# Graph layer and mixture of experts on one core: expert rows fetched by a summed table, the edge look-up moved ahead, one-hot rows made tile by tile

### What is the reference?

```python
# graph layer: x is normalised first, T = 19 node types, 4 heads
K, Q, V = (typed_linear(x, W, b, node_type) for W, b in ((Wk, bk), (Wq, bq), (Wv, bv)))
e0, e1, e2 = (time_emb(edge_attr[:, n], w_time, b_time) for n in range(3))   # cos(log(t + 1) * w + b)
att, v = edge_msgs(K[row], Q[col], V[row], e1, e2)       # att = (k . sum over heads of q) / sqrt(DK)
att_i, v_i = edge_msgs(K[col], Q[row], V[col], e2, e1)
att, att_i = seg_softmax(att, col, n), seg_softmax(att_i, row, n)
agg = segment_sum([v * att, e0], col) + segment_sum([v_i * att_i, e0], row)
y = typed_linear(concat(agg, agg), Wa, ba, node_type) + x
x = x0 + layernorm(y) * gamma[node_type] + beta[node_type]
# experts: xt = layernorm(x)
probs = softmax(xt @ Wr + br);  top_p, top_idx = top_k(probs, 2)
xe = layernorm(xt) * ln_g[e] + ln_b[e]                    # for each expert e
y[e] = gelu(xe @ W1[e] + b1[e]) @ W2[e] + b2[e]           # 256 -> 1024 -> 256
x = x + sum over the two chosen of (top_p / sum of top_p) * y[chosen]
```

### What was edited?

Four places change. (1) Experts: the normalised tokens are stored in order in a DRAM table `tokens_dram`; PE sums, over the 50 one-hot selections of token copies, a table that holds for each row of the expert list the lane and the number of the copy that stands there; from it come `tok_row` and `row_to` for all 57 tiles at once. The expert loop gathers its rows by an indirect transfer on GpSimd. The scattered list, its zero fill and `find_rows` are gone. The second normalisation's statistics move to the end of the stage before, its application from VectorE to GpSimd. (2) Edge stage: PE's look-up of a group precedes the turning of later records, and ScalarE takes the first values before it copies them. (3) Sums: the one-hot matrix of a group is made tile by tile, each ahead of one addition. (4) Typed layer: `y_out` has four buffers in place of two.

```diff
...
     typed_out_dram = nc.dram_tensor("typed_out", (d.TT * P, D), F32).ap()
-    TW = D + 4
-    sorted_dram = nc.dram_tensor("tokens_by_expert", (d.XT * P, TW), F32).ap()
+    tokens_dram = nc.dram_tensor("tokens", (NPAD, D), F32).ap()
...
-                act.dma_start(sorted_dram.rearrange("(t p) c -> p t c", p=P), zeros[:].unsqueeze(1).broadcast_to([P, d.XT, TW])).then_inc(zeros_out, 16)
...
@@ edge stage, ScalarE
                         stage_row(a + 4)
                         stage_rec(a + 4)
+                    take_values(a, 0)
+                    if has(a, 4, NG):
                         copy_rt(a + 4)
-                    take_values(a, 0)
...
@@ edge stage, PE
                 def step(a):
+                    at = blocks_of(nc, PE, 0, a)
+                    for n in range(2):
+                        look_up(a, n, at)
                     if has(a, 4, NG):
                         turn_rec(a + 4)
                     if has(a, 3, NG):
                         multiply(a + 3)
-                    at = blocks_of(nc, PE, 0, a)
-                    for n in range(2):
-                        look_up(a, n, at)
...
@@ sums, VectorE and PE
-                        def place_rows(a):
+                        def place_row(a, g):
                             if a.c >= 2:
-                                dve.wait_ge(summed, a.t * G - G)
-                            dve.tensor_tensor(key_hot[:, a.slot(2)], lane[:, 0:P].unsqueeze(1).broadcast_to([P, G, P]),
-                                              rel[:, way, ds(a.t * G, G)].unsqueeze(2).broadcast_to([P, G, P]),
+                                dve.wait_ge(summed, a.t * G + g + 1 - 2 * G)
+                            dve.tensor_scalar(key_hot[:, a.slot(2), g, :], lane[:, 0:P], rel[:, way, ds(a.t * G + g, 1)], None,
                                               ALU.is_equal).then_inc(hot_ready, 1)
...
                         def step(a):
-                            if has(a, 1, NG):
-                                place_rows(a + 1)
                             at = blocks_of(nc, DVE, way, a)
                             for g in range(G):
+                                if has(a, 1, NG):
+                                    place_row(a + 1, g)
                                 add(a, g, at)
...
                         def total(a):
-                            pe.wait_ge(hot_ready, a.t + 1)
                             for g in range(G):
+                                pe.wait_ge(hot_ready, a.t * G + g + 1)
...
@@ typed layer
-            y_out = room[:, 10:12, :]
+            y_out = sbuf(ctx, "y_out_a", [P, 4, D])
...
-                    wait_slot(dve, y_stored[h], a, 2, 16)
+                    wait_slot(dve, y_stored[s], a, 4, 16)
...
+                dve.wait_ge(xf_ready, NB)
+                layer_norm_stats(dve, a_var, a_std, link, xn, 2 * parts + 1)
                 dve.wait_ge(logits_ready, NB)
...
@@ expert preparation: SyncE, GpSimd
                     sp.dma_start(w2[:].rearrange("p e f c -> p (e f) c"), W2.rearrange("e (f p) c -> p (e f) c", p=P)).then_inc(w2_in, 16)
+                    for n in range(parts):
+                        cut = slice(n * SL, n * SL + SL)
+                        sp.wait_ge(normed, (n + 1) * SL)
+                        sp.dma_start(tokens_dram.rearrange("(b p) c -> p b c", p=P)[:, cut, :], xn[:, cut, :]).then_inc(tok_out, 16)
                     sp.wait_ge(w2_in, 16)
+                    sp.wait_ge(tok_out, 16 * parts)
...
-                        for n in range(TOP):
-                            pool.indirect_dma_start(sorted_dram[:, :], bass.IndirectOffsetOnAxis(ap=place_st[:, s, n:n + 1], axis=0),
-                                                    tok_st[:, s, :], None).then_inc(tok_sent[s], 16)
...
+                    for b in range(NB):
+                        pool.tensor_scalar(xn[:, b, :], xn[:, b, :], mean[:, b:b + 1], rstd[:, b:b + 1], ALU.subtract,
+                                           ALU.mult).then_inc(normed, 1)
...
+                    pool.tensor_tensor(marked[:, :, 1, :], in_tile[:], copy_no[:].unsqueeze(2).broadcast_to([P, NC, XT]),
+                                       ALU.mult).then_inc(copy_marked, 1)
...
@@ expert preparation: VectorE
-                    layer_norm_stats(dve, f_var, f_std, link, xn, 1)
...
+                    dve.tensor_tensor(in_tile[:], lane[:, 0:XT].unsqueeze(1).broadcast_to([P, NC, XT]),
+                                      place_t[:].unsqueeze(2).broadcast_to([P, NC, XT]), ALU.is_equal).then_inc(tile_found, 1)
+                    for c in range(0, NC, PIECE):
+                        dve.tensor_tensor(at_lane[:, c:c + PIECE, :], lane[:, 0:P].unsqueeze(1).broadcast_to([P, PIECE, P]),
+                                          place_l[:, c:c + PIECE].unsqueeze(2).broadcast_to([P, PIECE, P]), ALU.is_equal).then_inc(lane_found, 1)
...
-                    def stage(a):
...
+                    link(dve.tensor_copy(lane_of[:], ps_list[:, 0:XT]))
+                    link(dve.scalar_tensor_tensor(number[:], ps_list[:, XT:2 * XT], float(P), lane_of[:], ALU.mult, ALU.add))
...
+                    act.activation(marked[:, :, 0, :], in_tile[:], ACT.Copy, scale=lane_no[:, 0:1]).then_inc(lane_marked, 1)
...
+                    for c in range(NC):
+                        if c % PIECE == 0:
+                            pe.wait_ge(lane_found, c // PIECE + 1)
+                        last = pe.matmul(ps_list[:, 0:2 * XT], at_lane[:, c, :], marked[:, c].rearrange("p k t -> p (k t)"),
+                                         start=(c == 0), stop=(c == NC - 1))
...
@@ expert loop
-                        sp.dma_start(tok[:, s, :], sorted_dram[ds(a.t * P, P), :]).then_inc(tok_in[s], 16)
...
+                    def fetch(a):
+                        s = a.slot(4)
+                        wait_done(pool, xe_ready, a, 4)
+                        pool.sem_inc(pool_turn, 1)
+                        pool.indirect_dma_start(tok[:, s, :], None, tokens_dram[:, :],
+                                                bass.IndirectOffsetOnAxis(ap=tok_row[:, a.t:a.t + 1], axis=0)).then_inc(tok_in[s], 16)
...
-                        find_rows(a)
...
```

More of the change, by code:

```diff
@@ L712, in gnn_ffn_kernel @@
             rec_st = sbuf(ctx, "rec_st", [P, 4, C, 8])
-            zeros = sbuf(ctx, "zeros_s", [P, TW])
+            zeros = sbuf(ctx, "zeros_s", [P, D])
             ps_c = psum(ctx, "ps_c", [P, 512])
@@ L739, in _ @@
                 sp.wait_ge(tab_out, 16 * 5)
-                sp.wait_ge(zeros_out, 32)
+                sp.wait_ge(zeros_out, 16)
             @block.gpsimd
@@ L1453, in step @@
                         def step(a):
-                            if has(a, 1, NG):
-                                place_rows(a + 1)
                             at = blocks_of(nc, DVE, way, a)
                             for g in range(G):
+                                if has(a, 1, NG):
+                                    place_row(a + 1, g)
                                 add(a, g, at)
-                        place_rows(At(0, 0))
+                        for g in range(G):
+                            place_row(At(0, 0), g)
                         walk(dve, NG, step)
@@ L1512, in gnn_ffn_kernel @@
             a_in = sems(*[f"a_in{n}" for n in range(4)])
-            y_stored = sems("ya_stored0", "ya_stored1")
+            y_stored = sems(*[f"ya_stored{n}" for n in range(4)])
             vec_in = sems(*[f"vec_in{n}" for n in range(parts)])
@@ L1529, in _ @@
                                                 bass.IndirectOffsetOnAxis(ap=type_i[:, b:b + 1], axis=0)).then_inc(vec_in[b // SL], 16)
-                pool.wait_ge(y_stored[0], 16 * (TT - TT // 2))
-                pool.wait_ge(y_stored[1], 16 * (TT // 2))
+                for s in range(4):
+                    pool.wait_ge(y_stored[s], 16 * len(range(s, TT, 4)))
                 pool.wait_ge(a_sent, 16 * NB)
@@ L1600, in _ @@
                         copy_turned(b)
+                act.wait_ge(a_var, 2 * parts + 1)
+                act.activation(rstd[:], tmp_b[:], ACT.Sqrt).then_inc(a_std, 1)
             @block.vector
@@ L1629, in add_bias @@
                     wait_done(dve, with_bias, a)
-                    dve.tensor_tensor(y_out[:, h, :], y_out[:, h, :], ps_o[:, h, 0:D], ALU.add).then_inc(y_copied, 1)
+                    dve.tensor_tensor(y_out[:, s, :], y_out[:, s, :], ps_o[:, h, 0:D], ALU.add).then_inc(y_copied, 1)
                 walk(dve, TT, add_bias)
@@ L1744, in gnn_ffn_kernel @@
             gate = sbuf(ffn, "gate", [P, TOP, NB])
-            place_i = sbuf(ffn, "place_i", [P, NB + 4, TOP], I32)
             expert_i = sbuf(ffn, "expert_i", [P, XT], I32)
-            expert_no = sbuf(ffn, "expert_no", [P, XT])
-            unused_row = sbuf(ffn, "unused_row", [P, XT])
+            tok_row = sbuf(ffn, "tok_row", [P, XT], I32)
+            row_to = sbuf(ffn, "row_to", [P, XT], I32)
```

(80 more changed lines are left out.)

44 lines of the change are left out of this document (13 added, 31 removed).

### Where does the old version spend its time?

The page is one execution under the profiler, slowest core; times in us unless marked ns, Lnnn a source line. Parts: engine busy times, 40 slices in busy tenths (PEclk is TensorE's granted clock), DMA queues, the critical chain, the costliest instruction groups (busy, mean ns, idle before and its releaser), DMA issues. The chain is left out here.

```text
span 3770.2 us, 61256 instructions
## 1 busy us (share of the span) xinstructions
PE 2508.4 (67%) x12402; PEld 1476.5 (39%) x12403; DVE 2127.7 (56%) x4800; ACT 1268.1 (34%) x4787; POOL 1767.7 (47%) x1834
## 2 busy tenths in 40 slices
PE   3983666662666666666666488886888265089995
PEld 2442544440222222222222343345333134089994
DVE  9663766651555555555555677777777538322223
ACT  0222433331332333332333156653666111033331
POOL 3006777774777777777777323321333632511110
PEclk6895555555777887787787589996999695599997
DMA  8239111112666676676667257742666862355555
GB/s 272 87 102 308 65 53 53 53 37 83 209 201 206 208 214 205 201 214 206 205 205 206 63 145 182 179 127 73 173 172 173 273 204 68 135 179 181 181 181 176
DMA packets 460406, 608.56 MB, mean 161 GB/s; under 512 B 106626, under 2 KB 394758, under 8 KB 459831
## 3 DMA queue, kind: packets, MB, share of 16 engines
q1 hardware_dynamic: 366498, 378.96, 32.7%
q0 software_dynamic: 76096, 211.88, 19.2%
q10 hardware_dynamic: 17748, 16.97, 1.5%
HBM read 422.37 MB, written 185.20 MB: 161 GB/s over the span
## 5 line engine op out<-in xcount | busy, mean ns | idle before, releaser
L1474 PE MATMUL ps_key<-xn,key_hot 128*128 128x260 f32 x1760 | 584.7, 433 | 88.2 <-DVE acc L1451 69.4
L1202 PE MATMUL ps_dst<-wide,node_hot 128*128 x880 | 607.1, 854 | 10.8 <-ACT xn L1143 10.7
L1014 POOL DMA_INDIRECT messages_to_src<-xn,slot_st x440 | 428.7, 974 | 220.9 <-issue 142.7
L1004 POOL DMA_INDIRECT kv<-node_rows,row_st x440 | 421.4, 958 | 145.4 <-issue 133.4
L753 POOL DMA_INDIRECT edge_records<-rec_st,place x416 | 405.3, 974 | 129.9 <-issue 125.6
L1451 DVE TENSOR_TENSOR acc<-acc,ps_key 128x260 f32 x880 | 374.1, 425 | 157.1 <-PE ps_key L1474 104.9
L1474 PEld LDWEIGHTS ps_key<-xn,key_hot 128*128 128x128 f32 x1760 | 266.4, 189 | 406.2 <-DVE acc L1451 296.8
L1202 PEld LDWEIGHTS ps_dst<-wide,node_hot 128*128 128x128 f32 x880 | 234.6, 280 | 373.6 <-issue 373.6
L1143 ACT COPY xn<-ps_dst 128x384 f32<-128x384 f32 x220 | 105.4, 479 | 761.9 <-DVE prod L1075 761.9
L1065 DVE TENSOR_TENSOR ps_dst<-ps_dst,emb 128x128 f32<-128x128 f32 x220 | 64.9, 295 | 489.1 <-PE ps_dst L1202 488.5
L1188 PE MATMUL ps_rt<-ident,rec_group 128*32 128x128 f32 x110 | 33.7, 306 | 428.6 <-ACT rec_group L1107 419.5
(11 more groups left out here) (387 smaller groups left out, 5060.4 us busy)
## 6 DMA issues: line engine op xcount, KB each, us to landing
w<-in_L_ffn_W SPq DMA_DIRECT2D x57, 1024.0 KB
messages_to_dst<-kv SPq DMA_DIRECT2D x110, 512.0 KB, 4.1
xn<-messages_to_dst SPq DMA_DIRECT2D x110, 512.0 KB, 3.8
xn<-messages_to_src SPq DMA_DIRECT2D x110, 512.0 KB, 3.6
lo_row<-lo_rows SPq DMA_DIRECT2D x52, 512.0 KB
rel_row<-rel_rows SPq DMA_DIRECT2D x110, 128.0 KB, 4.5
kvq_by_type<-qkv SPq DMA_DIRECT2D x43, 252.0 KB, 2.0
w<-in_L_ffn_W SPq DMA_DIRECT2D x1, 8192.0 KB
```

The source lines that it names most:

```text
L1004: pool.indirect_dma_start(kv[:, s, g, 0:ROW], None, kvq_dram[:, :], bass.IndirectOffsetOnAxis(ap=row_st[:, s, g:g + 1], axis=0)).then_inc( ...
L1014: pool.indirect_dma_start(to_src_dram[:, :], bass.IndirectOffsetOnAxis(ap=slot_st[:, s, g:g + 1], axis=0), msg[:, s, g, :], None).then_inc ...
L1202: last = pe.matmul(ps_dst[:, g, 0:ROW], node_hot[:, h, g, :], tab[:, ds(at[g], 1), :].rearrange("p o c -> p (o c)"), start=True, stop=True)
L1474: pe.matmul(ps_key[:, g, 0:d.MSG], key_hot[:, a.slot(2), g, :], ring[:, a.slot(4), g, :], start=True, stop=True).then_inc(summed, 1)
```

### How fast was the old version?

| what | number |
|---|---|
| measured time, median of 3 runs | 3777.8 us (3774.9 to 3779.64) |
| the profiled execution: its own time, and the span of its profile | 3772.03 us, 3770.2 us |
| PE (TensorE) busy | 2508.4 us, 67% |
| VectorE busy | 2127.7 us, 56% |
| GpSimd (POOL) busy | 1767.7 us, 47% |
| ScalarE busy | 1268.1 us, 34% |
| DMA | 608.56 MB, mean 161 GB/s |

### What was expected?

GpSimd's indirect transfers were taken as the edge stage's floor, VectorE as pacing the sums, PE as holding the expert loop. Gains of 50 + 65 + 12 + 57 + 8 = 192 us gave 3585 us, range 3535 to 3640.

### What happened to the run time?

Run time went down by 2.7%.

The changed kernel took 3673.53 us (median of 4 runs, 3668.17 to 3679.01) against 3778.24 us for the kernel before: a ratio of 0.9725, 95% interval 0.9711 to 0.9739, or 105 us less. The profiled execution took 3668.17 us, its profile's span is 3665.4 us.

What follows compares the result with a forecast made beforehand.

Steps and rivals of the forecast that it cites:

- Edge stage: Edge stage: PE's look-up may overlap VectorE, so most of some 90 us of further waits go; GpSimd's transfers stay as floor; 50 us gained.
- Sums: Two sums: quarter selections fit partly into VectorE's 0.21 us gaps; a group takes 2.6 to 2.8 us, not about 3.05; 65 us gained.
- Typed layer: Typed output: it waits up to 2.2 us for a store; four buffers give back about 12 us.
- Expert preparation: Ahead of the experts: 50 scatters replaced, statistics moved, store follows W2; stage ends near 3240 in place of 3297: 57 us gained.
- One zero fill less: Zero fill of the scattered expert list: one fewer, 8 us gained.
- The way to slower that the forecast named: Sums: narrow selection nearly as dear as wide, 0.68 us a tile; 264 us over 220 groups, time about 3915 us; slower 0.02.

### Why was the prediction too hopeful?

The kernel got faster, as forecast, but by 105 us where 192 us were forecast, and 3673.5 us lies above the range of 3535 to 3640 us. **The main cause of the measured gain is the order of the edge stage together with the expert preparation: with the edge order alone put back the kernel took 3747.5 us, 74 us more than with the whole change, and the expert preparation shrank from 118.8 to 65.6 us in the trace. What failed is the forecast of the sums: 65 us of gain were counted there, and 20 us of loss came.**

- Edge stage: 50 us were forecast, on the ground that waits would go while GpSimd's 880 indirect transfers with their issue gaps form a floor. The stage went from 1204 to 1138 us: GpSimd's waits other than issue gaps fell from 90 to 36 us, the gaps from 276 to 257 us, and the transfers themselves took 7 us more. The mechanism was right and its size 16 us too small in this trace; VectorE and PE had 4 idle microseconds a group, but the 10.2 us of GpSimd's eight transfers kept most of them from counting.
- Sums: the forecast said that VectorE's additions, 0.64 us apart, leave gaps of 0.21 us in which quarters of the wide selection (the one-hot matrix of a whole group) fit, so that a group would take 2.6 to 2.8 us and 65 us would be gained. The gaps are there and the selections do fit, yet a group took 3.11 us in place of 3.02, and the sums 766.7 us in place of 746.9. With the wide selection put back alone the kernel took 3651.9 us and the sums 747.2 us: so the form itself costs 22 us, and without it the time would still lie above the range. This step failed twice.
  - It took the wide selection's 0.68 us for a cost. VectorE's queue reads the next group's four block numbers meanwhile (0.344 us, 220 times), and that stood under the selection: the addition behind it started 0.62 us after the selection with no idle time. In the new order the reading heads the step with nothing but the end of an addition (0.42 us) over it, so that, where the selection ahead was not itself prolonged (the next point), the first selection starts mostly 0.69 to 0.79 us after that addition in place of 0.34 us. At 0.35 us this is 77 us over 220 groups, all of the gain that was counted. With the lane numbers (the constant operand that a selection compares) in PSUM, where no selection was prolonged, the step from the last addition of a group to the first of the next was 0.98 us at the median, just as with the wide selection; this gap was all the idle time of note left ahead of the selections (81.6 us), and the sums took 741 us, about what the wide form takes. When 16 numbers were read at once the gap grew to 1.43 us (reading 1.10 us); when numbers were read only once for the whole loop, it went.
  - It did not count that GpSimd multiplies messages with their weights at the same time (the weighing). The narrow selection on SBUF operands takes 0.28 us alone but up to 0.95 us when it starts under a weighing of 0.94 us, as 164 of the 172 prolonged ones did; over 880 selections that is 78 us of VectorE's time (mean 370 against a median of 281 ns). Reading the lane numbers from PSUM ended this (340 to 353 ns) and took the kernel to 3644.6 us, 29 us less, the sums 25 us less. It is 25 and not 78 us largely since a prolonged selection at the end of a group had covered part of the reading behind it: inside the groups the mean step from addition to addition fell from 0.730 to 0.639 us, across their heads it rose from 0.918 to 1.078 us. The wide form is stretched too, but only by about 8 us in all (158.5 us against 220 times 0.684).
- Two runs that leave out the choice of the block (fixed node blocks 3576.3 us, block numbers read once ahead of the loop 3569.5 us) took more off than the reading, since their additions follow each other after 0.53 us, with no register worked out anew ahead of each. How their 94 and 104 us of the sums divide between the two stays open.
- Expert preparation: 57 us were forecast, 53 us came. The number held by luck, its ground did not. The forecast had the store behind W2's load as the end. W2 landed 28.6 us after its issue at 3145 us; what ended the stage was GpSimd's normalisation, 42.8 us for 25 blocks, with its marks, PE's sums and the row numbers after it. This is read from the trace; no run took the normalisation off GpSimd or put the preparation back.
- Typed layer: 12 us were counted for four output buffers, and it took 3.5 us more. VectorE's waits for a store (26.4 us before) are gone, but its waits for PE's product rose from 28.9 to 41.6 us, and its idle time without a releaser in the profile ahead of the first of each tile's two additions from 8.5 to 25.1 us. PE waited for the loads of its nodes 73.1 us before and 73.6 after, of which one wait of 61 us stands ahead of the first tile. These are the rows of the changed kernel's waits (us in total, times, longest):

```profile
PE ps_ta L1699 <- DMA scores<-nodes_by_type: 73.6, 13, 61.8
...
DVE y_out_a L1631 <- PE ps_o L1708: 41.6, 38, 3.5
...
DVE y_out_a L1627 <- issue: 25.1, 42, 1.0
```

  The loads are still issued behind each tile's second addition; the store was not the wait that ended last. What sets the pace in its place no run shows.
- One zero fill less: 8 us were forecast, and the edge stage began 8.1 us earlier. No run isolated it, and in the other runs, all without the fill, it began between 892.5 and 897.0 us, 3 to 8 us earlier than before.
- The way to slower that the forecast named, narrow selections as dear as wide ones, did not come: 0.37 us at the mean, against 0.68 us for the wide one.

### What carries over to other kernels?

Before an instruction is cut up to fill gaps, look at what its engine's queue does under it: a register read of 0.34 us cost nothing here under 0.68 us of work and nearly all of itself behind a short one. A piece that is moved beside another engine's work is priced by the durations that it has there (here 0.37 us at the mean), not by its best (0.28 us). Where one engine issues all indirect transfers of a stage, their time with the issue gaps is the floor, and a better order gains from the waits above it, here 54 us of some 90.

### What did the runs show of the hardware?

- VectorE's read of numbers from SBUF into registers grows with their count: 0.344 us for 4, 1.10 us for 16 at the median. Reading 16 at once made the sums 20 us longer; with the lane numbers in PSUM as well it made them 11 us shorter.
- A 128x128 selection on VectorE with its first operand in PSUM takes 0.346 us in place of 0.281 us, but is steady beside GpSimd.
- GpSimd's normalisation of 128x256 took 1.2 us at the median and up to 6.3 us where VectorE's took 0.41 us.
- In the edge stage PE worked longer for the same products while the stage got shorter. Windows from 1240 to 1990 us (busy us and count of PE, PE's weight loads, VectorE, ScalarE, GpSimd; granted clock, DMA share, GB/s), of the kernel before, the changed one, and the changed one with the wide selection put back, which has the same edge stage as the changed one:

```profile
1240.00:1990.00 750.00, 475.23 (x766) 178.56 (x765) 417.97 (x907) 231.08 (x834) 539.41 (x559) 0.79 0.69 208
```

```profile
1240.00:1990.00 750.00, 580.18 (x805) 213.60 (x805) 438.68 (x953) 244.59 (x878) 571.58 (x586) 0.67 0.70 217
```

```profile
1240.00:1990.00 750.00, 480.59 (x807) 179.83 (x806) 439.31 (x953) 242.81 (x877) 571.53 (x586) 0.81 0.70 218
```

The mean granted clock, between its levels of 1.2 and 2.4 GHz, was 0.79 before and 0.67 after, and a look-up product took 854 and 945 ns. That is not shown to come from the change: with the same edge stage in the third kernel the clock was 0.81 and the product 831 ns. The stage took 1138.1 us at 0.67 and 1140.5 us at 0.81, so PE's clock did not set its time.
